# Flamingo block on one core: last group's MLP in other banks, steps of tiles, pairs and chunks, new orders, fillers in the head

## The chip, the core and the metric

One core of a Trainium2 chip runs the whole program. The metric is the device time of one execution in microseconds (us), as the median of several executions. The profile is one such execution, recorded instruction by instruction; its span runs from the first to the last instruction, and its own time is somewhat longer than its span. Engines are called TensorE (PE in the rows, with PEld for its weight loads), VectorE (DVE), ScalarE (ACT), GpSimd (POOL) and SyncE (SP), which here issues transfers.

## What is computed

A gated block over 32 batch items of 128 rows and 128 features: cross attention over 120 context rows with a projection of two linear layers that queries and keys share, then an MLP whose inputs, weights and hidden values are rounded to 8-bit fixed point. Both are added to x, each times the tanh of a gate. Cut to what matters:

```python
def _proj(x, W1, b1, W2, b2):
    h = einsum('bsd,od->bso', x, W1) + b1
    return einsum('bsd,od->bso', h, W2) + b2
def attn(q, k, v1, mask, W1, b1, W2, b2):
    qk = einsum('bqd,bkd->bqk', _proj(q), _proj(k)) / sqrt(128) + mask
    return einsum('bqk,bkd->bqd', softmax(qk), v1)
def ffn(x, w1, b1, w2, b2):        # 128 -> 512 -> 128, quantized_linear rounds x, w, b
    h = relu(fixed_quant(quantized_linear(x, w1, b1)))
    return quantized_linear(h, w2, b2)
x = x + tanh(g_xattn) * attn(layernorm(x), ctx, ctx, mask, ...)   # x: 32 x 128 x 128
x = x + tanh(g_ffn) * ffn(layernorm(x), ...)
```

## The kernel before

One tile is one batch item, 128 x 128. The 32 tiles are taken in nine groups of 2, 4, 4, 4, 4, 4, 4, 4 and 2 tiles (`TILES`). Everything that a group needs comes in with blocks of one big array (`LOADS`): x (x0 to x8), keys (k0 to k8), values (v0 to v8), the mask, the projection's weights ("a") and the MLP's ("w").

The head folds the two projections into one matrix `Mk` (`fold_mm1`, `fold_cp1`, `fold_mm2`, `fold_cp2`), so that only the keys are projected. Then each group runs through the same stages. Attention: statistics of x on DVE (`stats1`), the root of the variance on POOL (`roots`), normalised x (`xn`, on POOL or DVE), its transpose on TensorE into bank_T (`transpose_x`), a copy on ScalarE (`copy_xT`); the keys times `Mk` into the same bank_T (`project_keys`) and a copy (`copy_keys`); scores into bank_S, row maxima on DVE, exponentials on ScalarE tile by tile, their transpose into bank_A, a copy (`copy_probsT`), the product with the values in bank_A again (`attend`), and the residual on DVE. MLP: `stats2`, `roots`, rounding to bytes (`quantise_pool`, `quantise_dve`), transpose into bank_H[0] and a copy (`transpose_xq`, `copy_xqT`), four hidden chunks of 128 into the four banks bank_H (`hidden`), a relu for each chunk on ScalarE or DVE, the output in bank_O over a base of constants (`mlp_out`), the result on DVE and a store of the group.

All eight PSUM banks are taken: T, S, A, O and the four H. bank_T holds in turn the transposed x and the projected keys, each waiting for the copy of the other.

The order in which an engine takes the steps is a table of numbers, `DUE`: each engine sorts its own steps by them (`schedule`), and its queue is in order. A step is mostly a whole group. `XN_ON_POOL`, `XQ_ON_POOL` and `RELU_ON_ACT` tell how many tiles or chunks of a group go to which engine. `OPENING` matmuls of zeros (`keep_warm`) stand ahead of everything on TensorE, into bank_H[3]; `FILLERS`, more of them further on, is empty.

Of the kernel before, what the change touches and what calls it, by code (L numbers as in the profile page):

```python
# [38 lines left out]
FILLERS = []

DUE = dict(
    fold_mm1=[426],
    spread_gates=[503],
    transpose_x=[650, 1013, 1426, 1803, 2184, 2570, 3071, 3712, 4533],
    fold_mm2=[645],
    project_keys=[790, 821, 1244, 1559, 1941, 2358, 2806, 3386, 4283],
    scores=[912, 1158, 1715, 2025, 2410, 2962, 3597, 4080, 4640],
    transpose_probs=[1070, 1610, 2129, 2527, 3136, 3543, 4026, 4550, 4989],
    attend=[1296, 1846, 2270, 2718, 3298, 3750, 4195, 4698, 5088],
    fold_base=[1494],  # L50
    transpose_xq=[2112, 2675, 3109, 3684, 4167, 4613, 5006, 5373, 5655],
# [1 line left out]
    mlp_out=[2614, 3174, 3838, 4406, 4862, 5142, 5395, 5666, 5918],
    copy_xT=[729, 1093, 1495, 1877, 2254, 2673, 3282, 4015, 4597],
    gate=[757],
    copy_ident=[789],
    copy_keys=[861, 942, 1356, 1696, 2114, 2491, 3001, 3532, 4355],
    negate_mask=[896],
    exponentials=[1018, 1544, 1963, 2304, 2792, 3381, 3864, 4389, 4895],
    copy_probsT=[1144, 1750, 2198, 2616, 3225, 3643, 4121, 4625, 5037],  # L60
    scale_weights=[1180],
    copy_base=[1926],
    copy_xqT=[2168, 2743, 3332, 3757, 4235, 4682, 5129, 5471, 5753],
    relu0=[2455, 2944, 3587, 4064, 4540, 4839, 5300, 5582, 5850],
    relu2=[2545, 3112, 3700, 4178, 0, 4971, 5414, 5696, 5921],
    relu1=[2581, 3055, 3807, 4284, 4731, 5072, 5357, 5639, 5885],
    relu3=[0, 3169, 0, 0, 0, 0, 0, 0, 0],
    stats1=[420, 617, 785, 1026, 1373, 1556, 1801, 2829, 3063],
    fold_cp1=[520],
    fold_cp2=[751],  # L70
    normalise_dve=[0, 915, 0, 0, 0, 0, 2504, 3286, 0],
    row_maxima=[986, 1275, 1931, 2272, 2739, 3337, 3793, 4252, 4773],
    reciprocals=[1157, 1770, 2353, 2820, 3147, 3588, 4047, 4765, 5129],
    residual=[1504, 2012, 2401, 2960, 3418, 3874, 4333, 4817, 5203],
    stats2=[1686, 2141, 2563, 3156, 3662, 4056, 4634, 4932, 5345],
    split_base=[2116],
    relu_dve3=[2362, 0, 3596, 4186, 4502, 5137, 5429, 5647, 5905],
    quantise_dve=[0, 2530, 0, 0, 0, 0, 0, 0, 5519],
    result=[2700, 3522, 3981, 4568, 5063, 5279, 5557, 5839, 6020],
    relu_dve2=[0, 0, 0, 0, 4437, 0, 0, 0, 0],  # L80
    roots=[521, 766, 1005, 1287, 1660, 1760, 1860, 2197, 2298, 2711, 3113, 3304, 3810, 4092, 4204, 4782, 5080, 5446],
    normalise_pool=[600, 875, 1114, 1487, 2025, 2398, 2811, 3404, 4304],
    widen_weights=[1387],
    quantise_pool=[1939, 2570, 2941, 3490, 3920, 4390, 4892, 5190, 5524],
    rstd1=[521, 766, 1005, 1387, 1487, 2304, 2825, 3327, 3887],
    rstd2=[1760, 2586, 2925, 3427, 3786, 4156, 4646, 5127, 5556],
    relu_dve0=[2395, 3042, 3646, 4067, 4557, 4860, 5142, 5580, 5848],
    relu_dve1=[2431, 3099, 3760, 4181, 4727, 4973, 5198, 5637, 5883],
# [654 lines left out]
```

## Time and profile before

| | |
|---|---|
| median of three executions | 65.33 us (65.17 to 65.5) |
| the profiled execution, its own time | 65.13 us |
| its span | 63.3 us |
| TensorE busy | 56.2 us (89%) |
| VectorE busy | 49.6 us (78%) |
| ScalarE busy | 49.1 us (77%) |
| GpSimd busy | 46.4 us (73%) |
| bytes moved | 9.08 MB |

Busy times are sums of records. Records of one engine overlap a little at their ends (a matmul of 128 columns is recorded with 0.22 us and the next starts 0.06 us after it), so a price of a step is better read from the chain of waits, which goes from start to start. The granted clock of TensorE is a share of its full speed: 1.00 is 2.4 GHz, 0.50 is 1.2 GHz. A few matmul records are missing.

### The profile page before, as it was taken

What the parts mean: (1) busy time and instruction counts of PE and PEld (TensorE: products, weight loads), DVE (VectorE), ACT (ScalarE), POOL (GpSimd) and SP (SyncE); (2) the same over time, 40 slices, a digit from 0 to 9 for tenths busy, and PEclk for the clock granted to TensorE, in tenths of its full rate; (3) what the DMA queues carried; (4) which work ended last, traced back from release to release, by engine and by line L of the source; (5) the groups of instructions that cost most, each with busy time, mean ns of one, the idle gap of its engine ahead of it and who ended that gap; (6) DMA issues with size and microseconds to landing.
All of it is one profiled execution on the core that took longest, in us unless ns stands there. A gap on an engine that the chain in (4) does not pass through costs nothing.

```text
span 63.3 us, 1540 instructions
## 1 busy us (share of the span) xinstructions
PE 56.2 (89%) x476; PEld 44.7 (71%) x481; DVE 49.6 (78%) x210; ACT 49.1 (77%) x137; POOL 46.4 (73%) x96
## 2 busy tenths in 40 slices
PE   3995799897899999999999999999999979898720
PEld 3994447574488887994998599797878867547410
DVE  4798465569977997969996998999996996974730
ACT  0900626994987999999999999999997993969700
POOL 5969789989999989989969908979907979430000
PEclk9999955899999999999999999999999999999998
DMA  0899999999995000002000040040004004214042
GB/s 0 218 303 331 374 405 420 421 427 416 417 414 198 15 0 5 0 0 88 0 10 0 0 160 5 0 166 5 0 0 167 9 0 166 113 53 166 10 166 83
DMA packets 3466, 9.08 MB, mean 143 GB/s; under 512 B 385, under 2 KB 1026, under 8 KB 3458
## 3 DMA queue, kind: packets, MB, share of 16 engines
q1 hardware_dynamic: 3312, 8.85, 37.2%
q10 hardware_dynamic: 146, 0.13, 0.6%
q8 instruction: 4, 0.07, 0.4%
q14 instruction: 4, 0.03, 0.1%
HBM read 6.88 MB, written 2.10 MB: 142 GB/s over the span
## 4 chain that ended last, share of the span: by engine, by line
PE 51%; ACT 28%; DMA 9%; another core or an unknown queue 2%; SPq 2%; issue 2%; DVE 1%; ACTq 1%
ACT h L580 10%; PE bank_S L439 10%; PE bank_A L455 9%; DMA feed_sb<-in_feed 9%; PE bank_T L416 8%; ACT pr L559 7%; PE bank_O L496 7%; PE bank_H L481 5%; PE bank_T L429 5%; PE bank_A L448 4%; ACT xaT L553 2%; ACT prT L566 2%; PE bank_H L470 2%; SPq L312 2%
## 5 line engine op out<-in xcount | busy, mean ns | idle before, releaser
L349 POOL TENSOR_TENSOR rs<-ve,half 128x4 f32<-128x4 f32 (+1 forms) x18 | 16.9, 940 | 7.7 <-DVE nm L605 7.7
L580 ACT ACTIVATE h<-bank_H,fb_q 128x512 int8<-128x512 f32 (+1 forms) x27 | 16.5, 648 | 2.5 <-remote 1.5
L365 POOL TENSOR_SCALAR xq<-feed_sb,nm,rs 128x128 int8<-128x128 f32 x30 | 13.2, 454 | 0.6 <-POOL rs L349 0.2
L600 DVE BATCH_NORM_STATS2 st<-feed_sb 128x6 f32<-128x256 f32 x32 | 12.2, 418 | 1.4 <-DMA feed_sb<-in_feed 1.4
L559 ACT ACTIVATE pr<-sc,mn 128x120 f32<-128x120 f32 x32 | 12.3, 397 | 0.5 <-DVE mn L647 0.5
L357 POOL TENSOR_SCALAR xn<-feed_sb,nm,rs 128x128 f32<-128x128 f32 x28 | 12.2, 446 | 0.3
L659 DVE SCALAR_TENSOR_TENSOR feed_sb<-bank_A,rec,feed_sb 128x128 f32<-128x128 f32 x32 | 9.1, 342 | 2.3 <-PE bank_A L455 2.1
L439 PEld LDWEIGHTS bank_S<-kpT,xaT 128*128 128x128 f32 x64 | 8.7, 200 | 2.2 <-issue 1.7
L455 PE MATMUL bank_A<-feed_sb,prT 120*128 120x128 f32 x64 | 9.1, 281 | 0.3 <-ACT prT L566 0.3
L439 PE MATMUL bank_S<-kpT,xaT 128*128 128x120 f32 x64 | 9.2, 286 | 0.2 <-ACT xaT L553 0.2
L496 PE MATMUL bank_O<-w_q,h 128*128 128x128 bf16 x128 | 9.1, 219 | 0.2
L553 ACT ACTIVATE xaT<-bank_T 128x512 f32<-128x512 f32 (+1 forms) x9 | 5.0, 554 | 5.1 <-PE bank_T L429 5.1
L647 DVE CUSTOM_DVE_ANT_0 sc<-bank_S,mask_neg 128x120 f32<-128x120 f32 x32 | 7.2, 277 | 2.1 <-PE bank_S L439 2.1
L455 PEld LDWEIGHTS bank_A<-feed_sb,prT 120*128 120x128 f32 x64 | 7.9, 191 | 1.1 <-ACT prT L566 0.7
L690 DVE SCALAR_TENSOR_TENSOR y_sb<-bank_O,tg_out,feed_sb 128x512 f32<-128x512 f32 (+1 forms) x9 | 6.2, 689 | 3.0 <-PE bank_O L496 3.0
L416 PE MATMUL bank_T<-feed_sb,Mk 128*128 128x480 f32 (+1 forms) x16 | 8.2, 595 | 0.3 <-ACT xaT L553 0.2
L496 PEld LDWEIGHTS bank_O<-w_q,h 128*128 128x128 bf16 x128 | 7.5, 98 | 0.7 <-ACT h L580 0.7
L481 PE MATMUL bank_H<-xqT,w_q 128*128 128x512 bf16 (+1 forms) x31 | 7.3, 352 | 0.3
L559 ACT ACTIVATION_READ_ACCUMULATOR pr<-sc,mn 128x1 f32 x32 | 6.5, 202 | 0.0
L682 DVE TENSOR_SCALAR h<-bank_H,fb_q 128x512 int8<-128x512 f32 (+1 forms) x9 | 6.0, 682 | 0.1
L548 ACT ACTIVATE kpT<-bank_T,wk_neg 128x480 f32<-128x480 f32 (+1 forms) x8 | 5.0, 629 | 1.2 <-PE bank_T L416 1.1
L429 PE MATMUL bank_T<-ident,xn 128*128 128x128 f32 x32 | 5.6, 297 | 0.4 <-ACT kpT L548 0.4
(72 smaller groups left out, 80.4 us busy)
## 6 DMA issues: line engine op xcount, KB each, us to landing
feed_sb<-in_feed SPq DMA_DIRECT2D x3, 752.0 KB, 10.4
out_y<-y_sb SPq DMA_DIRECT2D x7, 256.0 KB, 2.0
feed_sb<-in_feed SPq DMA_DIRECT2D x2, 496.0 KB, 10.0
feed_sb<-in_feed SPq DMA_DIRECT2D x1, 624.0 KB, 12.8
feed_sb<-in_feed SPq DMA_DIRECT2D x1, 514.0 KB, 7.3
feed_sb<-in_feed SPq DMA_DIRECT2D x2, 256.0 KB, 4.7
feed_sb<-in_feed SPq DMA_DIRECT2D x1, 512.0 KB, 9.3
feed_sb<-in_feed SPq DMA_DIRECT2D x1, 504.0 KB, 14.0
```

The costliest lines, as they stand in the source:

```text
L349: nc.gpsimd.tensor_tensor(rs[:, cols], ve[:, cols], half[:, 0:cols.stop - cols.start], ALU.pow).then_inc(rs_done, 1)
L357: nc.gpsimd.tensor_scalar(xn[g % RING][:, tile(j)], x_of(g, j), nm1[:, of(g, j, 1)], rs[:, root_cols(1, g, j)], ALU.add, ALU.mult).then_in ...
L365: nc.gpsimd.tensor_scalar(low_byte(xq16[g % RING], tile(j)), x_of(g, j), nm2[:, of(g, j, 1)], rs[:, root_cols(2, g, j)], ALU.add, ALU.mult ...
L416: nc.tensor.matmul(bank_of_keys(g)[:, cols(g, K)], Mk[:, :], fed(f"k{g}"), start=True, stop=True).then_inc(kp_ready, 1)
L439: mm = nc.tensor.matmul(bank_S[:, j * K:(j + 1) * K], xaT[g % RING][:, tile(j)], kpT[g % RING][:, j * K:(j + 1) * K], start=True, stop=True)
L455: mm = nc.tensor.matmul(bank_A[:, tile(j)], prT[g % RING][:, tile(j)], v_of(g, j), start=True, stop=True)
L481: nc.tensor.matmul(bank_H[c][:, cols(g)], w1_q[:, c * P:(c + 1) * P], xqT[g % RING][:, cols(g)], start=True, stop=True).then_inc(h_ready, 1)
L496: mm = nc.tensor.matmul(bank_O[:, tile(j)], h16[g % RING][:, at].bitcast(BF16), w2_q[:, c * D:(c + 1) * D], start=False, stop=(j == TILES[ ...
L559: nc.scalar.activation(pr[i][:, j, :], sc[i][:, j, :], ACT.Exp, scale=-1.0, bias=mn[:, of(g, j, 1)], accum_out=den[:, of(g, j, 1)]).then_i ...
L580: nc.scalar.activation(low_byte(h16[g % RING], hcols(c, g)), bank_H[c][:, cols(g)], ACT.Relu, bias=fb1_q[:, c:c + 1]).then_inc(h_act[c], 1)
L600: nc.vector.bn_stats(st[:, at:at + 6], x_pair(g, j)).then_inc(st_done, 1)
L659: nc.vector.scalar_tensor_tensor(out=x_of(g, j), in0=bank_A[:, tile(j)], scalar=rec[:, of(g, j, 1)], in1=x_of(g, j), op0=ALU.mult, op1=ALU ...
```

## The change

What is computed and loaded stays. The change has these parts.

- Steps become smaller. Normalised and rounded tiles are single steps, with a letter per tile for the engine (`XN`, `XQ`; P is POOL, V is DVE): 23 of 32 xn tiles on POOL where it was 28, 26 of 32 xq tiles where it was 30. Scores, transposed probabilities, attention, row maxima, exponentials and residual go in pairs of tiles; hidden and output in chunks, with the base apart (`out_base`); `RELU` names the engine of each chunk (26 on ScalarE, 10 on DVE; 27 and 9 before).
- The last group's hidden chunks 0 and 1 go into bank_A and bank_S, its chunks 2 and 3 into bank_H[0] and bank_H[1], its output into bank_T.
- Buffers: xn and kpT have a place for every tile; scores and probabilities rotate in eight pairs. Some shared semaphores are split.
- The gate's product moves from bank_O to bank_S; the fillers write bank_O.
- 25 opening matmuls instead of 30, then fillers of 26, 2, 6, 4 and 4 at five places of the head.
- All of `DUE` is new, and so the order of every engine. The constants of POOL stand behind its fill of h16.

```diff
-OPENING = 30
-FILLERS = []
+OPENING = 25
+FILLERS = [26, 2, 6, 4, 4]
...
-RELU_ON_ACT = [3, 4, 3, 3, 2, 3, 3, 3, 3]
+XN = 'PPVPPPVPVVPPPVPPPPPVPPVPVPVPPPPP'
+XQ = 'PPPPVPPVPPPPPVPVVPPPPPPPPPPPVPPP'
+RELU = ['AAAV', 'AAVV', 'AAVA', 'AAAV', 'VAAA', 'AAVA', 'AAVA', 'AAVA', 'AAAV']
...
-    hidden=[2222, 2857, 3438, 3956, 4314, 4786, 5253, 5535, 5813],
+    hidden0=[310, 510, 640, 790, 1000, 1180, 1280, 1380, 1470],
+    hidden1=[370, 520, 680, 830, 1050, 1220, 1320, 1440, 1480],
...
+        def turn(c, g):
+
+            return C * g + c if g < LAST else C * g + c - 2
+
+        def hidden_ps(c, g):
+            bank = (bank_A, bank_S)[c] if g == LAST and c < 2 else bank_H[turn(c, g) % MLP_BANKS]
+            return bank[:, 0:TILES[g] * D]
+
+        def out_ps(g):
+            return (bank_O if g < LAST else bank_T)[:, 0:TILES[g] * D]
...
             def keep_warm(n):
                 for _ in range(n):
-                    nc.tensor.matmul(bank_H[3][:, 0:P], zeros_h[:, :], zeros_h[:, :], start=True, stop=True)
+                    nc.tensor.matmul(bank_O[:, P:2 * P], zeros_h[:, :], zeros_h[:, :], start=True, stop=True)
...
-            def scores(g):
-                pe.wait_ge(xT_out, g + 1)
-                if g == 0:
-                    pe.wait_ge(kp_out, 1)
-                else:
+            def scores(p):
+                g = GROUP[p]
+                if HALF[p] == 0:
+                    pe.wait_ge(xT_out, g + 1)
+                    pe.wait_ge(kp_out, g + 1)
+                if g and HALF[p] == 0:
                     pe.wait_ge(masked, START[g])
...
+            def hidden(c):
+                def stage(g):
+                    if g == 0:
+                        pe.wait_ge(w1_up, 1)
+                    if g == LAST and c < 2:
+
+                        pe.wait_ge(x2_done, B)
+                    elif turn(c, g) < MLP_BANKS:
+                        pe.wait_ge(kp_out, keys_before(bank_H[turn(c, g)]))
+                    else:
+                        before, of_group = (turn(c, g) - MLP_BANKS) % C, (turn(c, g) - MLP_BANKS) // C
+                        wait_chunk(pe, before, of_group)
+                    pe.wait_ge(xqT_out, g + 1)
+                    nc.tensor.matmul(hidden_ps(c, g), w1_q[:, c * P:(c + 1) * P], xqT[g % RING][:, cols(g)],
+                                     start=True, stop=True).then_inc(h_up[c], 1)
+                return stage
...
+            def mlp_out(c):
+                def stage(g):
                     wait_chunk(pe, c, g)
+                    added[g] += 1
+                    bank = out_ps(g)
                     for j in range(TILES[g]):
                         at = slice(c * N + j * D, c * N + (j + 1) * D)
-                        mm = nc.tensor.matmul(bank_O[:, tile(j)], h16[g % RING][:, at].bitcast(BF16),
+                        mm = nc.tensor.matmul(bank[:, j * D:(j + 1) * D], h16[g % RING][:, at].bitcast(BF16),
                                               w2_q[:, c * D:(c + 1) * D], start=False,
-                                              stop=(j == TILES[g] - 1 and c == C - 1))
-                mm.then_inc(o_ready, 1)
+                                              stop=(j == TILES[g] - 1 and added[g] == C))
+                    if added[g] == C:
+                        mm.then_inc(o_ready, 1)
+                return stage
```

TensorE's queue in the head before, from the opening matmuls to the probabilities of group 0. A name's last digit is its buffer (group modulo four) or its H bank.

```order
L382 MATMUL bank_H3<-zeros_h 128x128 x30
L389 MATMUL bank_H1<-feed_sb 128x129
L399 MATMUL bank_O<-row_sb,ones 128x2
L393 MATMUL bank_H2<-Wc2,Wc 128x128
L394 MATMUL bank_H1<-bc,Wc2 128x1
L429 MATMUL bank_T<-ident,xn_0 128x128 x2
L416 MATMUL bank_H0<-feed_sb,Mk 128x240
L416 MATMUL bank_T<-feed_sb,Mk 128x480
L439 MATMUL bank_S<-kpT_0,xaT_0 128x120 x2
L429 MATMUL bank_T<-ident,xn_1 128x128 x4
L448 MATMUL bank_A<-ident,pr_0 120x128 x2
```

Here the matmuls of zeros stand at the start alone. The same stretch of TensorE's queue after the change:

```order
L423 MATMUL bank_O<-zeros_h 128x128 x25
L437 MATMUL bank_H1<-feed_sb 128x129
L423 MATMUL bank_O<-zeros_h 128x128 x26
L441 MATMUL bank_H2<-Wc2,Wc 128x128
L443 MATMUL bank_H1<-bc,Wc2 128x1
L448 MATMUL bank_S<-row_sb,ones 128x2
L481 MATMUL bank_T<-ident,xn 128x128 x2
L470 MATMUL bank_H0<-feed_sb,Mk 128x240
L423 MATMUL bank_O<-zeros_h 128x128 x2
L470 MATMUL bank_T<-feed_sb,Mk 128x480
L495 MATMUL bank_S<-kpT,xaT_0 128x120 x2
L423 MATMUL bank_O<-zeros_h 128x128 x6
```

Fillers now stand behind the first weight product, ahead of the keys of group 1 and behind the scores of group 0; the gate's small product moved behind the second weight product.

ScalarE's queue in the head before, from behind the copy of xT of group 1 to the copy of xT of group 3 (`mp_8`, `fb2_8` and `w1_q` are the scaling of the MLP's weights, `pr` the exponentials):

```order
L566 ACTIVATE prT_0<-bank_A,tg 120x256
L532 ACTIVATE mp_8<-feed_sb 128x1028
L534 ACTIVATE fb2_8<-row_sb 1x128
L536 ACTIVATE w1_q<-mp_8 128x512
L548 ACTIVATE kpT_2<-bank_T,wk_neg 128x480
L553 ACTIVATE xaT_2<-bank_T 128x512
L559 ACTIVATE pr_1,den<-sc_1,mn 128x120 x4
L548 ACTIVATE kpT_3<-bank_T,wk_neg 128x480
L566 ACTIVATE prT_1<-bank_A,tg 120x512
L553 ACTIVATE xaT_3<-bank_T 128x512
```

The four exponentials of group 1 are one piece behind xT of group 2. The same stretch of ScalarE's queue after the change (`pr` is numbered by pairs there), up to what stands ahead of the copy of xT of group 3:

```order
L614 ACTIVATE mp_8<-feed_sb 128x1028
L616 ACTIVATE fb2_8<-row_sb 1x128
L618 ACTIVATE w1_q<-mp_8 128x512
L645 ACTIVATE prT_0<-bank_A,tg 120x256
L628 ACTIVATE kpT<-bank_T,wk_neg 128x480
L638 ACTIVATE pr_1,den<-sc_1,mn 128x120 x2
L633 ACTIVATE xaT_2<-bank_T 128x512
L638 ACTIVATE pr_2,den<-sc_2,mn 128x120 x2
L622 CAST base_h<-bank_O 64x128
L628 ACTIVATE kpT<-bank_T,wk_neg 128x480
L645 ACTIVATE prT_1<-bank_A,tg 120x512
L599 CAST ident_h<-ident 128x128
```

The scaling moved ahead of the probabilities of group 0, the exponentials of group 1 are split around xT of group 2, and the copies of base and identity moved in.

TensorE's queue at the end before, from the hidden chunks of the last full group (names without numbers of buffers but for h):

```order
L481 MATMUL bank_H<-xqT,w_q 128x512 x4
L470 MATMUL bank_H<-ident_h,xq_0 128x128 x2
L491 MATMUL bank_O<-base_h,units_h 128x128 x4
L496 MATMUL bank_O<-w_q,h_3 128x128 x16
L481 MATMUL bank_H<-xqT,w_q 128x256 x4
L491 MATMUL bank_O<-base_h,units_h 128x128 x2
L496 MATMUL bank_O<-w_q,h_0 128x128 x8
```

Group 7's four chunks go as one piece and the last group's come behind group 7's output. After the change, from the first hidden chunk of the same group:

```order
L549 MATMUL bank_H<-xqT,w_q 128x512
L575 MATMUL bank_O<-w_q,h_2 128x128 x16
L533 MATMUL bank_H<-ident_h,xq_0 128x128 x2
L549 MATMUL bank_H<-xqT,w_q 128x512 x3
L549 MATMUL bank_A<-xqT,w_q 128x256
L549 MATMUL bank_S<-xqT,w_q 128x256
L563 MATMUL bank_O<-base_h,units_h 128x128 x4
L549 MATMUL bank_H<-xqT,w_q 128x256 x2
L575 MATMUL bank_O<-w_q,h_3 128x128 x16
L563 MATMUL bank_T<-base_h,units_h 128x128 x2
L575 MATMUL bank_T<-w_q,h_0 128x128 x8
```

Group 6's output (h_2) moved between group 7's chunks, and all four hidden chunks of the last group stand ahead of group 7's output.

## Rows read from the trace of the kernel before

**Rows 1.** Stretches: start:end length, busy us PE, PEld, DVE, ACT, POOL, granted clock, DMA.

```profile
8.20:11.60 3.40, 3.40 (x12) 2.00 (x10) 2.48 (x12) 1.76 (x7) 3.07 (x7) 0.50 1.01 412
...
17.70:43.90 26.20, 26.03 (x228) 22.58 (x232) 23.39 (x117) 25.50 (x75) 22.66 (x42) 1.00 0.16 60
43.90:55.90 12.00, 11.23 (x127) 9.03 (x127) 10.69 (x35) 10.39 (x28) 8.37 (x17) 1.00 0.18 68
55.90:61.20 5.30, 3.97 (x44) 2.43 (x40) 3.13 (x5) 3.31 (x7) 0.20 (x1) 1.00 0.27 100
```

**Rows 2.** ScalarE's timeline in the head: start, duration, what, [wait before it <- releaser].

```profile
9.50 0.66 ACT L548 ACTIVATE kpT<-bank_T,wk_neg 128x480 f32<-128x480 f32 x1 [1.14 <-PE bank_T L416]
10.67 0.40 ACT L559 ACTIVATE pr<-sc,mn 128x120 f32<-128x120 f32 x1 [0.51 <-DVE mn L647]
...
15.55 0.60 ACT L553 ACTIVATE xaT<-bank_T 128x512 f32<-128x512 f32 x1 [0.81 <-PE bank_T L429]
...
19.40 0.60 ACT L553 ACTIVATE xaT<-bank_T 128x512 f32<-128x512 f32 x1 [0.63 <-PE bank_T L429]
```

**Rows 3.** TensorE's timeline in the head, opening matmuls and second weight product.

```profile
0.98 3.38 PE L382 MATMUL bank_H<-zeros_h 128*128 128x128 bf16 x30 [0.98 <-POOL zeros_h L328]
...
5.86 0.49 PE L393 MATMUL bank_H<-Wc 128*128 128x128 f32 x2 [0.66 <-DVE Wc L627]
```

**Rows 4.** Chain of waits, in order of time: start, us, what (f32 matmuls count twice).

```profile
7.84 1.62 PE bank_T L416 x2
9.46 0.86 PE bank_S L439 x4
...
10.67 0.78 ACT pr L559 x4
...
12.43 0.95 ACT mp L532
...
20.26 0.87 PE bank_T L416 x2
...
34.63 0.81 PE bank_T L416 x2
...
35.49 0.81 PE bank_H L481 x3
...
36.74 0.89 PE bank_S L439 x8
37.62 0.22 PE bank_H L470 x4
37.85 0.44 PE bank_T L429 x4
38.29 0.89 PE bank_A L455 x8
...
39.41 0.89 PE bank_O L496 x16
```

**Rows 5.** The end: TensorE's timeline (first row), then the chain of waits.

```profile
55.93 1.04 PE L481 MATMUL bank_H<-xqT,w_q 128*128 128x512 bf16 x4
...
56.35 1.85 ACT h L580 x3
...
59.86 0.37 ACT h L580
...
60.72 0.48 DVE y_sb L690
```

**Rows 6.** Timelines of POOL and DVE, rounded tiles on either engine.

```profile
25.61 1.40 POOL L365 TENSOR_SCALAR xq<-feed_sb,nm,rs 128x128 int8<-128x128 f32 x3
39.75 1.31 POOL L365 TENSOR_SCALAR xq<-feed_sb,nm,rs 128x128 int8<-128x128 f32 x3
...
25.58 0.34 DVE L616 TENSOR_SCALAR xn<-feed_sb,st,rs 128x128 f32<-128x128 f32 x1
25.83 0.41 DVE L672 TENSOR_SCALAR xq<-feed_sb,st,rs 128x128 int8<-128x128 f32 x1
```

More of the change, by code:

```diff
@@ L37 @@
+XN = 'PPVPPPVPVVPPPVPPPPPVPPVPVPVPPPPP'
+XQ = 'PPPPVPPVPPPPPVPVVPPPPPPPPPPPVPPP'
+RELU = ['AAAV', 'AAVV', 'AAVA', 'AAAV', 'VAAA', 'AAVA', 'AAVA', 'AAVA', 'AAAV']
+KEYS_IN_H = 1
+MLP_BANKS = 4
+XQ_BANK = 'H0'
+LOADS = ['a', 'x0', 'm k0', 'x1', 'k1 v0', 'x2', 'k2 x3', 'w', 'v1 x4 k3', 'x5 v2', 'k4 x6 v3',
+         'k5 x7 v4', 'k6 x8 v5', 'k7 v6', 'k8 v7 v8']
 ACT_LOADS = [0]
-OPENING = 30
-FILLERS = []
+OPENING = 25
+FILLERS = [26, 2, 6, 4, 4]
 DUE = dict(
[L42 to L51, printed above, removed]
-    hidden=[2222, 2857, 3438, 3956, 4314, 4786, 5253, 5535, 5813],
[L53 to L88, printed above, removed]
-)
@@ L92 @@
-class Share(list):
-    def before(self, g):
-        return sum(self[:g])
+    fold_mm1=[10],
+    keep_warm0=[15],
+    fold_mm2=[20],
+    spread_gates=[30],
+    transpose_x=[40, 80, 140, 210, 320, 440, 580, 730, 920],
+    project_keys=[50, 60, 120, 170, 240, 350, 530, 650, 840],
+    keep_warm1=[55],
+    scores=[70, 100, 110, 190, 200, 250, 300, 360, 420, 540, 570, 660, 690, 860, 890, 1010],
+    keep_warm2=[75],
+    transpose_probs=[90, 160, 180, 280, 290, 400, 410, 550, 560, 670, 700, 850, 870, 1020, 1030, 1200],
@@ new lines, in transpose_probs, with attend @@
+            def transpose_probs(p):
+                for t in (2 * p, 2 * p + 1):
+                    pe.wait_ge(exp_done, t + 1)
+                    if t == 2 * p and p and HALF[p] == 0:
+                        pe.wait_ge(x2_done, START[GROUP[p]])
+                    mm = nc.tensor.transpose(bank_A[0:K, tile(t)], pr[p % PR_RING][:, t % 2, :], ident[:, :])
+                mm.then_inc(pT_ready, 1)
+            def attend(p):
+                g = GROUP[p]
+                if HALF[p] == 0:
+                    pe.wait_ge(pT_out, g + 1)
+                    wait_block(pe, f"v{g}")
+                for t in (2 * p, 2 * p + 1):
+                    mm = nc.tensor.matmul(bank_A[:, tile(t)], prT[g % RING][:, tile(t)], v_of(t),
@@ L504, in _ @@
                      transpose_probs=transpose_probs, attend=attend, transpose_xq=transpose_xq,
-                     hidden=hidden, mlp_out=mlp_out)
+                     out_base=out_base, **{f"hidden{c}": hidden(c) for c in range(C)},
+                     **{f"mlp_out{c}": mlp_out(c) for c in range(C)})
         @block.scalar
@@ L571, in copy_xqT @@
                 nc.scalar.copy(xqT[g % RING][:, cols(g)], low_byte(xqT_ps, cols(g))).then_inc(xqT_out, 1)
+            begun = []
             def relu(c):
                 def stage(g):
-                    act.wait_ge(h_ready, C * g + c + 1)
-                    if g == 0 and c == 0:
+                    act.wait_ge(h_up[c], g + 1)
+                    if not begun:
                         act.wait_ge(quantd, 3)
```

431 lines of the change are left out of this document (241 added, 190 removed).

## Prediction, before the changed kernel was run

> **What bounds the kernel now.** I read the stretches first, then the waits of ScalarE in the head, then the chain of waits, and last the waits at the end. [rows 1] cut the run by what limits it. Between 17.70 and 43.90 TensorE is busy 26.03 of 26.20 us and ScalarE 25.50: both are full, DVE has 2.81 us left and POOL 3.54. So nothing in this stretch gets shorter unless TensorE's or ScalarE's work does, and the change takes almost none away. What can be won is how early this full stretch begins and how much idle time follows it. In 8.20 to 11.60 the granted clock is 0.50, that is 1.2 GHz, while TensorE is busy all the time; before and after it is 1.00 (2.4 GHz). [rows 2] show what that costs ScalarE: between its first copy of the head and the one at 19.40 it waits 1.14 (keys of group 1), 0.51 (row maxima of group 0), 0.81 and 0.63 (transposes of groups 2 and 3), 3.09 us in all. At the end both have gaps: in the last 5.30 us of [rows 1] TensorE is busy for 3.97 and ScalarE for 3.31.
>
> **The sum's frame.** The profiled execution took 65.13 us, span 63.3; the median of the runs shown is 65.33, 0.2 more. In [rows 4] one whole group of four tiles costs TensorE: projection 0.81, hidden layer 0.86 (the row's 0.81 holds three of the four matmuls, one record is missing; I add the 0.05 of waiting ahead of it), scores 0.89, transposed xq 0.22, transposed x 0.44, transposed probabilities 0.44 as well (same count and size), attention 0.89 to 0.95, base 0.22 (like the xq row), output 0.89. From the projection of group 4 at 20.26 to the end, the steps left add up by these prices to 36.9 us (projections 3.66, scores 4.84, probabilities 2.86, attention 5.98, x 1.98, xq 1.76, hidden 6.9, base 1.77, output 7.13). The last result starts at 60.72 [rows 5], just behind TensorE, so TensorE idles about 3.5 us behind 20.26, nearly all of it after 43.9. Both kernels have these 36.9 us; the change can win only ahead of them or out of the 3.5.
>
> **Head: fillers.** The opening matmuls go at 3.38/30 = 0.113 us each [rows 3]. Five fewer open, so the first weight product can start up to 0.5 us earlier if its block is there. Then 26 fillers run where TensorE waited 0.66 us for DVE [rows 3]: at the opening's pace 2.9 us, at 2.4 GHz half of it, 1.5 us. From about 4.4, with the first few at the low clock, they end near 6.0 instead of leaving TensorE free at 5.86. I price that delay at 0.15 us, and it is hidden, because DVE's next step that wants the product still has the statistics of group 1 in front of it. Bounds: 0 and 1.2 us (all at the low clock). What the fillers buy: TensorE stays at work in the time before 8.2, and the later 2, 6, 4 and 4 fillers fill its waits up to 15. If the clock stays up, the projection of group 1 costs 0.81 in place of 1.62 and the scores of group 0 0.44 in place of 0.86 [rows 4]; 1.23 us, all on the chain, since the projection starts when its keys land (7.84) in both kernels and the exponentials of group 0 hang on the row maxima behind it. I take 1.2; bounds 0 and 1.23.
>
> **Head: order.** ScalarE's wait of 0.81 goes: the new order puts the exponentials of the first pair of group 1 (two tiles, 0.78 in [rows 4]) between the keys and xT of group 2, just where it waited. I take 0.8 (0.4 to 0.81). The wait of 0.63 shrinks: the copies of base and identity move ahead of it, and half of group 1's transposed probabilities (0.22) leave TensorE's queue just ahead of the transposes that it waits for. I take about half, 0.35 (0 to 0.63). That makes 2.35. Next late is the load of the MLP weights: their scaling on ScalarE (at 12.43, [rows 4]) would be reached 1.2 us and one copy earlier, near 11, and no row says when the block landed. I hold back 0.25 for that (bounds 0 and 1.4). **Head: -2.1 us.**
>
> **Middle: pairs, single tiles, chunks.** TensorE's work is the same. One relu moves from ScalarE to DVE (1.85/3 = 0.62 on ScalarE [rows 5], taken as the same on DVE), and 9 tiles of xn and xq move from POOL to DVE (0.34 to 0.41 by record; the second in [rows 6] starts 0.25 behind the first, so 0.3 each). Five of them fall in the head, where DVE waits; four and the relu, 1.8 us, in the stretch where DVE has 2.81 us left. Cover: that idle time. Cost if it is gone: 1.8. I take 0. The new TensorE order has 133 rows for 90, so it can stop at more places; with both engines full in [rows 1], a late input goes straight to the end. I followed each row of TensorE's new order with the prices above from 18.1 on: the inputs come from ScalarE and DVE 0.1 to 1 us before they are wanted, and one wait of 0.25 is left, on xn of group 4. **Middle: 0** (0 to +1.8). The banks of group 8 (its first two hidden chunks in the attention's banks, its output in that of x) act only in the tail.
>
> **Tail.** From the start of the last full group's hidden chunks, 55.93, to the end of the last result, 60.72 + 0.48, is 5.27 us [rows 5], of which TensorE works 3.07 (hidden 0.86, xq 0.11, base 0.22, output 0.89, and 0.99 for the half group). In the new order the output of group 6 (0.89) also stands behind that point, so it fills TensorE's wait, and the half group's relus no longer queue for the chunk banks. ScalarE's queue from there, with 0.6 for a relu and 0.37 for a half one [rows 5]: a relu left over from group 6, one of group 7, some 0.3 of waiting for the transposed xq, its copy (as a half relu), two relus, three half relus, together 4.2; then the last two matmuls (0.11), the result (0.48) and hand-overs, 1.0: 5.2 us with 3.96 of TensorE's work. Waiting falls from 2.2 to 1.2. I take **-1.0** (0 to -1.6). The out DMA behind it is the same 128 KB.
>
> **Sum:** 65.13 - 2.1 + 0 - 1.0 = 62.0 against the profiled execution; 62.2 against the median.
>
> **One rule against the change.** In [rows 6] three POOL tiles take 1.40 us beside two DVE tiles and 1.31 without: 0.09 for two. The Trainium skill (SBUF — State Buffer, "Who interferes with whom") says that a DVE tensor_scalar in a two-port mode locks GpSimd out of their shared ports for the whole instruction; by it each of DVE's tiles would hold POOL up for its full 0.34. The rows show an eighth to a seventh of that here, so the sum goes by them. The full price is the third rival below.
>
> **Rivals.**
> - *The clock falls all the same.* The head's work is still short steps with hand-overs between. Then 1.2 is lost, and the order's share is left: 65.13 - 1.15 - 0.8 = 63.2, against the median 63.4. For it: the clock fell while TensorE was still doing weight products and transposes. Against it: 42 fillers in just those waits. The Trainium skill (TensorE: Matmul & The Clock Gate, Part 4) says that transposes do not count as busy as matmuls do; by that the clock hangs on the fillers and the fp32 matmuls, and this rival gains. No row here parts the two.
> - *DVE becomes the bound of the middle.* Its 2.81 us are waits for others that stay, and the 1.8 come on top: 62.2 + 1.8 = 64.0.
> - *POOL is held up by DVE's tiles in the head.* Five more at 0.34 are 1.7 us on the transposes of group 4: 62.2 + 1.6 = 63.8. Against it stand the 0.09 above.
> - *The steps wait for each other (slower).* TensorE's queue is in order; hidden chunks, halves of the scores and of the attention now stand between steps of other groups, and each waits on a relu or a row maximum. 43 more places at which it can stop; at 0.08 us each the gain of 3.1 is gone (3.4 lost), and from there it is slower than before. At 0.1 each it is 62.2 + 4.3 = 66.5, my price for this case. Against it: TensorE is full in [rows 1] with the same kinds of step.
>
> **How the numbers follow.** Forecast 62.2: 0.55. Clock falls: 0.17. DVE: 0.11. POOL: 0.05. Steps wait: 0.12. A measurement of this kernel can tell about 0.5%, 0.33 us. The first four are faster by more, but where DVE or the clock cost more than I allow (0.07 of their 0.33) the time lands within 0.5%. So faster 0.82, same 0.07, slower 0.11. Low end: 62.2 less the good bounds, 0.25 (weights) + 0.28 (third wait of the head) + 0.6 (tail) and some 0.45 of the 1.5 us that TensorE idles between 43.9 and 55.93, which the sum leaves as they are: 60.6. The high end takes in the clock, DVE and POOL and some of both, 64.8.
>
> **What would show it.** Right: granted clock 1.00 from 8 to 12; projection of group 1 at 0.81; that of group 4 starting near 18.1; TensorE full from 16 to 49; from the last full group's hidden chunks to the last result near 5.2 us with a transposed xq and an output inside. Wrong: a stretch at 0.50 in the head; ScalarE waiting for the MLP weights; waits of TensorE for relus or of the row maxima for DVE between 18 and 45.

## The result and the profile after

The changed kernel took 62.59 us (61.97 to 63.28, four executions), the kernel before beside it 65.41 (65.17 to 65.67): a ratio of 0.954, interval 0.945 to 0.962. The forecast was 62.2, with 60.6 to 64.8 as its range. The profiled execution took 62.7 us, its span 60.9. In later runs the kernel before also had executions near 64.0 beside those at 64.6 to 65.9; against the faster ones alone the changed kernel, run again, stands at 0.977 (0.967 to 0.987), and no trace of them was kept.

Busy times and the chain, from the page of the changed kernel:

```profile
PE 56.6 (93%) x518; PEld 47.5 (78%) x518; DVE 52.5 (86%) x220; ACT 48.8 (80%) x136; POOL 42.8 (70%) x87
...
PE 90%; DVE 2%; ACT 1%; issue 1%; POOL 0%; POOLq 0%
```

The chain that ended last now runs over TensorE for 90% of the span.

The stretches of [rows 1] in the changed kernel, with the same columns; the last one ends with its last result:

```profile
8.20:11.60 3.40, 3.26 (x23) 2.28 (x24) 3.08 (x15) 2.61 (x9) 3.02 (x6) 1.00 1.02 417
17.70:43.90 26.20, 26.13 (x231) 23.16 (x229) 25.79 (x126) 25.53 (x82) 21.38 (x40) 1.00 0.14 51
43.90:55.90 12.00, 11.90 (x134) 9.25 (x134) 10.54 (x33) 10.92 (x24) 6.78 (x13) 1.00 0.24 89
55.90:58.50 2.60, 2.08 (x33) 1.72 (x30) 2.00 (x4) 1.74 (x5) 0.00 (x0) 1.00 0.27 101
```

The granted clock stays at 1.00 (2.4 GHz) where it was 0.50. The middle is as full as it was, and DVE is full too: 25.79 of 26.20, from 23.39. From 43.90 to 55.90 TensorE's idle time fell from 0.77 to 0.10.

TensorE's timeline in the head, which answers to [rows 3] and the start of [rows 4] (start, duration, line, what):

```profile
4.29 2.29 PE L423 MATMUL bank_O<-zeros_h 128*128 128x128 bf16 x26
6.42 0.44 PE L441 MATMUL bank_H<-Wc 128*128 128x128 f32 x2
...
8.22 1.04 PE L470 MATMUL bank_T<-feed_sb,Mk 128*128 128x480 f32 x2
9.10 0.60 PE L495 MATMUL bank_S<-kpT,xaT 128*128 128x120 f32 x4
...
19.04 1.04 PE L470 MATMUL bank_T<-feed_sb,Mk 128*128 128x480 f32 x2
```

The fillers end at 6.58, so the second weight product starts at 6.42 where it was 5.86, and the projection of group 1 at 8.22 where it was 7.84. It then takes 0.88 from start to start, in place of 1.62.

ScalarE's timeline in the head, which answers to [rows 2]:

```profile
9.30 0.66 ACT L628 ACTIVATE kpT<-bank_T,wk_neg 128x480 f32<-128x480 f32 x1 [0.69 <-PE bank_T L470]
10.06 0.40 ACT L638 ACTIVATE pr<-sc,mn 128x120 f32<-128x120 f32 x1
...
14.93 0.60 ACT L633 ACTIVATE xaT<-bank_T 128x512 f32<-128x512 f32 x1
...
18.30 0.60 ACT L633 ACTIVATE xaT<-bank_T 128x512 f32<-128x512 f32 x1
```

The waits of 0.51, 0.81 and 0.63 are gone from these copies and exponentials; the forecast had the second go and the third shrink. Yet the copy of group 3 comes at 18.30, only 1.1 us sooner.

The end, which answers to [rows 5]: the timeline, TensorE's rows and then DVE's:

```profile
55.52 0.27 PE L549 MATMUL bank_A<-xqT,w_q 128*128 128x256 bf16 x1
55.65 0.27 PE L549 MATMUL bank_S<-xqT,w_q 128*128 128x256 bf16 x1
...
56.20 1.06 PE L575 MATMUL bank_O<-w_q,h 128*128 128x128 bf16 x16
57.09 0.27 PE L563 MATMUL bank_T<-base_h,units_h 128*128 128x128 f16 x2
57.20 0.78 PE L575 MATMUL bank_T<-w_q,h 128*128 128x128 bf16 x8
...
57.29 0.75 DVE L772 SCALAR_TENSOR_TENSOR y_sb<-bank_O,tg_out,feed_sb 128x512 f32<-128x512 f32 x1 [0.41 <-PE bank_O L575]
58.02 0.48 DVE L772 SCALAR_TENSOR_TENSOR y_sb<-bank_T,tg_out,feed_sb 128x256 f32<-128x256 f32 x1
```

The half group's first hidden chunks now run into bank_A and bank_S ahead of the output of group 7 (56.20), and its own output (57.20) runs beside the result of group 7 (57.29) instead of behind it.

### The profile page after: what moved, and what is told of

It is laid out like the page before. It is cut to its first block, busy times and chain, and to the rows that moved or that the text cites. A ratio compares the mean times of both kernels' runs of the same rounds, so it can differ in the third digit from the quotient of the medians.

```text
span 60.9 us, 1645 instructions
## 1 busy us (share of the span) xinstructions
PE 56.6 (93%) x518; PEld 47.5 (78%) x518; DVE 52.5 (86%) x220; ACT 48.8 (80%) x136; POOL 42.8 (70%) x87
## 2 busy tenths in 40 slices
DMA packets 3466, 9.08 MB, mean 149 GB/s; under 512 B 385, under 2 KB 1026, under 8 KB 3458
## 4 chain that ended last, share of the span: by engine, by line
PE 90%; DVE 2%; ACT 1%; issue 1%; POOL 0%; POOLq 0%
PE bank_A L513 12%; PE bank_S L495 12%; PE bank_H L549 11%; PE bank_O L575 11%; PE bank_T L470 11%; PE bank_O L423 9%; PE bank_A L504 7%; PE bank_T L481 6%; PE bank_H L533 4%; PE bank_O L563 3%; DVE y_sb L772 2%; ACT pr L638 1%; PE bank_H L437 1%; PE bank_H L470 1%; PE bank_O L456 1%
## 5 line engine op out<-in xcount | busy, mean ns | idle before, releaser
L663 ACT ACTIVATE h<-bank_H,fb_q 128x512 int8<-128x512 f32 (+1 forms) x24 | 14.9, 655 | 0.4 <-PE bank_H L549 0.4
L404 POOL TENSOR_SCALAR xq<-feed_sb,nm,rs 128x128 int8<-128x128 f32 x26 | 11.5, 454 | 0.5
L549 PE MATMUL bank_H<-xqT,w_q 128*128 128x512 bf16 (+1 forms) x34 | 11.2, 360 | 0.0
L396 POOL TENSOR_SCALAR xn<-feed_sb,nm,rs 128x128 f32<-128x128 f32 x23 | 10.4, 455 | 0.3
L513 PEld LDWEIGHTS bank_A<-feed_sb,prT 120*128 120x128 f32 x64 | 8.4, 191 | 0.4
L470 PE MATMUL bank_T<-feed_sb,Mk 128*128 128x480 f32 (+1 forms) x16 | 7.6, 559 | 0.0
L423 PE MATMUL bank_O<-zeros_h 128*128 128x128 bf16 x67 | 6.7, 272 | 1.0 <-POOL zeros_h L366 1.0
L423 PEld LDWEIGHTS bank_O<-zeros_h 128*128 128x128 bf16 x67 | 6.1, 129 | 1.7 <-POOL zeros_h L366 1.0
L764 DVE TENSOR_SCALAR h<-bank_H,fb_q 128x512 int8<-128x512 f32 (+1 forms) x10 | 6.8, 691 | 0.2 <-PE bank_H L549 0.2
L645 ACT ACTIVATE prT<-bank_A,tg 120x512 f32<-120x512 f32 (+1 forms) x9 | 5.7, 638 | 0.3 <-PE bank_A L504 0.3
```

Source lines behind the costliest of these rows:

```text
L396: nc.gpsimd.tensor_scalar(xn[:, t * D:(t + 1) * D], x_of(t), nm1[:, t:t + 1], root_of(1, t), ALU.add, ALU.mult).then_inc(xn_pool, 1)
L404: nc.gpsimd.tensor_scalar(low_byte(xq16[g % RING], tile(t)), x_of(t), nm2[:, t:t + 1], root_of(2, t), ALU.add, ALU.mult).then_inc(xq_pool, 1)
L423: nc.tensor.matmul(bank_O[:, P:2 * P], zeros_h[:, :], zeros_h[:, :], start=True, stop=True)
L470: nc.tensor.matmul(bank_of_keys(g)[:, cols(g, K)], Mk[:, :], fed(f"k{g}"), start=True, stop=True).then_inc(kp_ready, 1)
L513: mm = nc.tensor.matmul(bank_A[:, tile(t)], prT[g % RING][:, tile(t)], v_of(t), start=True, stop=True)
L549: nc.tensor.matmul(hidden_ps(c, g), w1_q[:, c * P:(c + 1) * P], xqT[g % RING][:, cols(g)], start=True, stop=True).then_inc(h_up[c], 1)
```

## Where the time went, in three pieces

Three points cut every run: the start of the projection of group 1 (P1), that of group 4 (P4), and the end of the last result. They are read from TensorE's timeline and DVE's last row of each profiled execution; W is the start of the second weight product.

| kernel | W | P1 | P1 to P4 | P4 to end | median us (lowest to highest) |
|---|---|---|---|---|---|
| before | 5.86 | 7.84 | 12.26 | 41.10 | 65.41 (65.17 to 65.67) |
| changed | 6.42 | 8.22 | 10.82 | 39.46 | 62.59 (61.97 to 63.28) |
| e1, no fillers | 5.94 | 7.82 | 10.89 | 39.55 | 63.12 (62.4 to 65.96) |
| e2, 10 first fillers | 5.55 | 9.08 | 11.84 | 39.55 | 64.15 (62.51 to 64.61) |
| e3, before with fillers | 6.90 | 8.40 | 11.25 | 41.10 | 64.6 (64.55 to 64.7) |
| e4, gate early | 6.06 | 7.50 | 10.84 | 39.42 | 62.86 (61.97 to 64.2) |
| e5, old banks | 6.57 | 8.37 | 10.82 | 40.90 | 63.68 (63.3 to 64.28) |
| e7, five tiles on POOL | 6.58 | 8.38 | 10.82 | 39.67 | 62.97 (62.49 to 63.02) |
| e8, gate later | 6.86 | 8.56 | 10.80 | 39.49 | 62.85 (62.16 to 63.05) |
| e9, before, fillers, banks | 5.82 | 7.80 | 11.40 | 41.12 | 64.22 (63.89 to 64.61) |
| e10, gate early, 18 fillers | 5.61 | 7.71 | 10.97 | 39.51 | 62.42 (62.2 to 62.82) |
| e11, changed again | 6.63 | 8.43 | 10.83 | 39.56 | 63.03 (62.18 to 63.22) |
| e12, gate early again | 6.12 | 7.57 | 10.81 | 39.53 | 62.34 (62.04 to 64.55) |

Against before, the end moved by 2.70 us: +0.38 in P1, -1.44 from P1 to P4, -1.64 from P4 to the end. The two later pieces hardly vary among kernels that agree in them (10.80 to 10.97 with the new order and a full clock), so a part of the change is read from its own piece, however far the medians scatter. P1 does vary: the same kernel has 8.22 and, in e11, 8.43, so its 0.38 is that of one execution.

## Experiments on the head

**e1: no fillers.**

```diff
-OPENING = 25
-FILLERS = [26, 2, 6, 4, 4]
+OPENING = 30
+FILLERS = []
```

> The changed kernel with 30 opening matmuls and no fillers. Theory: the fillers hold the granted clock at 1.00 through the head, but the first 26 also delay the second weight product from 5.9 to 6.6 us. Without them that product starts near 5.9 again (0.6 to 0.7 earlier), a stretch at 0.50 comes back between about 8 and 12, and the projection of group 1 and the scores of group 0 cost 1.2 us more: net +0.5, about 63.1 us. Rival A (the clock does not matter on this path, only the delay does): -0.6, about 62.0. Rival B (the clock is worth its full 1.2 and the delay is hidden): 63.8.

Measured: 63.12. The median is the theory's, the trace is not: in the profiled execution (62.4) the clock stayed up without fillers, and W (5.94) and P1 (7.82) were early. Two of the other three had a mean granted clock of 0.972 and took 63.1; the last took 65.96 with a clock of 1.0, and why is open. The medians differ by 0.5 us, but the executions overlap, so what the fillers buy in the median is not settled. Where the clock holds without them, they cost 0.4 us of P1.

**e2: 10 first fillers in place of 26.**

```diff
-FILLERS = [26, 2, 6, 4, 4]
+FILLERS = [10, 2, 6, 4, 4]
```

> The changed kernel with 10 instead of 26 fillers behind the first weight product. Theory: those 26 run for 2.1 us, most of them at the low clock, and hold up the second weight product, so that 16 fewer let it start near 5.9 in place of 6.6; if the other work still holds the clock, the kernel gains 0.5: about 62.1 us. Rival (the 26 are what holds the clock): a stretch at 0.50 in the head and about 63.1 us, as without any fillers.

Its stretch of 8.20 to 11.60, columns as above:

```profile
8.20:11.60 3.40, 3.40 (x14) 2.16 (x14) 1.45 (x5) 1.03 (x2) 3.08 (x6) 0.56 1.02 417
```

TensorE's timeline there:

```profile
7.90 1.17 PE L470 MATMUL bank_H<-feed_sb,Mk 128*128 128x240 f32 x2 [1.06 <-DVE Mk L710]
9.08 1.91 PE L470 MATMUL bank_T<-feed_sb,Mk 128*128 128x480 f32 x2
```

DVE's timeline ahead of `Mk`:

```profile
6.62 0.76 DVE L681 BATCH_NORM_STATS2 st<-feed_sb 128x6 f32<-128x256 f32 x2 [1.11 <-DMA feed_sb<-in_feed]
```

TensorE waited 1.06 ahead of the projection of group 0, and the clock was at half speed in what followed: P1 to P4 took 11.84 in place of 10.82. But the wait itself came from a late load: DVE, whose queue has the statistics of group 1 ahead of `Mk`, stood 1.11 us for the x of group 1, and those statistics start at 6.62 where they start at 5.82 in the changed kernel. So this trace shows the clock low behind a long wait, and not that the 16 missing fillers alone brought it down. The counts speak for the fillers: three of the four executions here have a mean clock of 0.969 to 0.972 (the fourth, at 62.51, has 1.0), two of four in e1, and 9 of the 31 executions of the kernel before that ran beside e1 to e12 lie below 0.98. With 26 or 18 first fillers none of 52 does; e6, left out here, has stops of its own further on.

**e3: the kernel before, with the fillers alone.**

```diff
-OPENING = 30
-FILLERS = []
+OPENING = 25
+FILLERS = [26, 2, 6, 4, 4]
...
+    keep_warm0=[430],
+    keep_warm1=[800],
+    keep_warm2=[920],
+    keep_warm3=[1100],
+    keep_warm4=[1250],
```

> The kernel before with 25 opening matmuls and the same fillers at the same places, its orders and banks untouched. Theory: the clock stays at 1.00, which brings the exponentials of group 0 about 0.6 us forward after the delay of the second weight product; ScalarE's waits of 0.81 and 0.63 behind it stay, being of the order: about 64.8 us, 0.6 below the kernel before. Rival A (fillers carry most of the gain): 63 us. Rival B (the delay eats it all): 65.4 us or more.

Its stretch from P1 to P4, columns as above:

```profile
8.40:19.65 11.25, 10.79 (x78) 7.86 (x76) 8.98 (x47) 9.47 (x29) 10.96 (x21) 1.00 1.02 413
```

ScalarE's timeline in it:

```profile
15.11 0.60 ACT L558 ACTIVATE xaT<-bank_T 128x512 f32<-128x512 f32 x1 [0.81 <-PE bank_T L434]
...
18.96 0.60 ACT L558 ACTIVATE xaT<-bank_T 128x512 f32<-128x512 f32 x1 [0.63 <-PE bank_T L434]
```

Measured: 64.6, as expected. From P1 to P4 it takes 11.25, the kernel before 12.26: the clock is worth 1.01 there. What is left to the new order is 11.25 to 10.82, 0.43 us. The old order's waits of 0.81 and 0.63 on ScalarE are still here, at the full clock. The same piece in the changed kernel:

```profile
8.22:19.04 10.82, 10.62 (x75) 7.99 (x76) 9.72 (x50) 9.50 (x28) 9.74 (x18) 1.00 1.02 417
```

Idle time of TensorE falls from 0.46 to 0.20, but these busy times bound nothing: 1.43 and 1.27 us of them are fillers, and the changed order without fillers (e1) takes 10.89 for the piece. The copies of xT tell more. That of group 2 comes 6.71 behind P1 in both kernels, so the wait of 0.81 ahead of it was worth nothing there; from it to the copy of group 3 it takes 3.37 in place of 3.85. The chain of waits of e3 in this stretch:

```profile
15.11 0.60 ACT xaT L558
15.71 1.51 ACT pr L564 x8
...
17.26 0.33 PE bank_A L453
```

And that of the changed kernel, all on TensorE from the first of these rows to the second:

```profile
14.27 0.63 PE bank_T L481 x4
...
17.82 0.44 PE bank_T L481 x4
```

In e3 the last of TensorE's transposed probabilities waits for the last of the four exponentials of group 1, which all stand behind the copy. With two of them ahead of it the chain leaves ScalarE, and TensorE's own work sets the pace before the whole 0.81 is won.

**e4 and e12: the gate's product ahead of the first fillers, its tanh behind the first copy of x** (one kernel, on two chips).

```diff
-    spread_gates=[30],
+    spread_gates=[12],
...
-    gate=[10],
+    gate=[25],
```

> The changed kernel with the gate's small product ahead of the 26 fillers and its tanh on ScalarE behind the first copy of xT, as it stood in the kernel before. Theory: in the changed kernel the copy of xT of group 0 waits behind the gate on ScalarE (7.69 where it was 6.85), and with it bank_T, so that the projection of group 1 starts at 8.22 and not when its keys land; undone, it starts 0.3 us earlier and the kernel takes about 62.3 us. Rival (the second weight product alone sets the head): no change, 62.6 us.

> The changed kernel with only the gate moved ahead of the first fillers (tanh behind the first copy), for a median beside the other two. Theory (0.36 us less between the second weight product and the projection of group 1): 62.2 to 62.4. Rival (the spread of the clock covers it): 62.6 to 62.9.

TensorE's timeline in e4:

```profile
4.60 1.62 PE L423 MATMUL bank_O<-zeros_h 128*128 128x128 bf16 x26
6.06 0.44 PE L441 MATMUL bank_H<-Wc 128*128 128x128 f32 x2
...
7.50 1.02 PE L470 MATMUL bank_T<-feed_sb,Mk 128*128 128x480 f32 x2
```

From W to P1 it takes 1.44 (e12: 1.45), the changed kernel 1.80: the gate's place costs 0.36. In both profiled executions the fillers also ran at the full pace, 1.6 us for 26. The medians are 62.86 and 62.34; the changed kernel has 62.59 and, beside the second of them, 63.03. So the 0.36 is shown in the piece and not in the median.

**e8: the gate later, behind the first transposes.**

```diff
-    spread_gates=[30],
+    spread_gates=[45],
...
-    gate=[10],
+    gate=[25],
```

> The changed kernel, but the gate's product and its tanh stand behind the first transpose of x and its copy on TensorE and ScalarE. Theory (the gate ahead of that copy holds bank_T, so that the projection of group 1 starts at 8.22 and not when its keys have landed): the copy starts 0.3 to 0.5 us sooner, the projection of group 1 about 0.3 us sooner, and the end 0.2 to 0.4 us sooner, 62.2 to 62.4 in the median. Rival (the fillers and the slow opening set that place, not the gate): no change, 62.6.

Missed: P1 came at 8.56, not sooner. The product now stood on TensorE between those transposes and the projection of group 0; from W to P1 it still took 1.70, 0.10 less than in the changed kernel. The theory that bank_T alone was held was too narrow: the gate costs TensorE's queue its time in either place between W and P1.

**e10: the gate early and 18 first fillers.**

```diff
-FILLERS = [26, 2, 6, 4, 4]
+FILLERS = [18, 2, 6, 4, 4]
...
-    spread_gates=[30],
+    spread_gates=[12],
...
-    gate=[10],
+    gate=[25],
```

> The changed kernel with the gate's product ahead of the first fillers, its tanh behind the first copy, and 18 fillers there in place of 26. From the start of the projection of group 1 to the end the runs with a full clock all took 50.3 us; with 18 fillers the projection starts at 7.2 to 7.5 (8.22 in the changed kernel). Theory (the clock stays full with 18): 61.6 to 62.0 in the median, faster than both kernels. Rival (18 are too few to hold it): a stretch at half the clock in some executions, median 62.8 or more.

**e11: the changed kernel again, beside it.**

> The changed kernel itself, on the chip of these runs: 62.6, single executions from 62.0 to 63.3 by the place where the clock rises under the first 26 fillers.

TensorE's timeline in e10:

```profile
5.61 0.44 PE L441 MATMUL bank_H<-Wc 128*128 128x128 f32 x2
7.09 0.67 PE L470 MATMUL bank_H<-feed_sb,Mk 128*128 128x240 f32 x2 [0.27 <-DVE Mk L710]
7.71 1.02 PE L470 MATMUL bank_T<-feed_sb,Mk 128*128 128x480 f32 x2
```

DVE's timeline ahead of the folded matrix `Mk`:

```profile
5.80 0.77 DVE L681 BATCH_NORM_STATS2 st<-feed_sb 128x6 f32<-128x256 f32 x2 [0.30 <-DMA feed_sb<-in_feed]
```

Measured: 62.42, six executions from 62.2 to 62.82; the changed kernel beside it 63.03, 62.18 to 63.22. The full clock held, yet the 61.6 to 62.0 were missed: W was early, but DVE had waited 0.30 for the x of group 1, whose statistics stand ahead of the folded matrix, and so P1 came at 7.71. Against the kernel before the two stand at 0.975 (0.968 to 0.981) and 0.977 (0.967 to 0.987), so no gain of e10 over the changed kernel is shown.

## Experiments on the end and the middle

**e5: the change with the last group in its old banks.**

```diff
-            return C * g + c if g < LAST else C * g + c - 2
+            return C * g + c
...
-            bank = (bank_A, bank_S)[c] if g == LAST and c < 2 else bank_H[turn(c, g) % MLP_BANKS]
+            bank = bank_H[turn(c, g) % MLP_BANKS]
...
-            return (bank_O if g < LAST else bank_T)[:, 0:TILES[g] * D]
+            return bank_O[:, 0:TILES[g] * D]
```

> The changed kernel, but the last group's hidden chunks stay in the four H banks and its output in bank_O. Theory (the banks carry part of the tail's gain): the last output then has to wait for the result of the group before, which ends at about 58.0 us in the changed kernel's profile, and then takes its matmuls (about 0.5) and its own result (0.48): +0.6 to +0.9 us, 63.2 to 63.5 in the median. Rival (the chunks alone carry it): within 0.2 us of the changed kernel's 62.59.

The timeline at its end, DVE, TensorE, DVE:

```profile
58.03 0.75 DVE L767 SCALAR_TENSOR_TENSOR y_sb<-bank_O,tg_out,feed_sb 128x512 f32<-128x512 f32 x1 [0.41 <-PE bank_O L570]
...
58.84 0.29 PE L558 MATMUL bank_O<-base_h,units_h 128*128 128x128 f16 x2 [0.85 <-DVE y_sb L767]
...
59.61 0.48 DVE L767 SCALAR_TENSOR_TENSOR y_sb<-bank_O,tg_out,feed_sb 128x256 f32<-128x256 f32 x1 [0.83 <-PE bank_O L570]
```

Measured: 63.68, more than either side expected; from P4 to the end 40.90, that is 1.44 more than with the new banks and only 0.20 less than before. TensorE waits 0.85 for the result of group 7 before it may write bank_O, and DVE 0.83 for TensorE.

**e9: the kernel before with the fillers of e3 and the new banks.**

```diff
+            bank = bank_H[c] if g < LAST else (bank_A, bank_S, bank_H[0], bank_H[1])[c]
...
+            return (bank_O if g < LAST else bank_T)[:, 0:TILES[g] * D]
...
+                    elif g == LAST and c < 2:
+                        pe.wait_ge(x2_done, B)
+                    elif g == LAST:
+                        wait_chunk(pe, c - 2, g - 1)
...
+                elif g == LAST:
+                    pe.wait_ge(kp_out, G)
+                    pe.wait_ge(xT_out, G)
```

> The kernel before with the fillers (which alone took 64.6) and with the last group's banks as in the change: hidden chunks 0 and 1 in bank_A and bank_S, 2 and 3 in bank_H[0] and bank_H[1], output in bank_T; whole steps and the old order stay. Theory (banks and order only work together): the half group's hidden chunks still stand behind the output of group 7 on TensorE, and its last relu on ScalarE, at 59.86 in the kernel before, still sets the end: within 0.2 us of 64.6. Rival (the banks alone carry the tail's gain of 1.4): 63.2 to 63.4.

Its timeline at the end, TensorE, ScalarE, DVE:

```profile
56.64 1.36 PE L517 MATMUL bank_O<-w_q,h 128*128 128x128 bf16 x16
...
57.83 0.27 PE L499 MATMUL bank_A<-xqT,w_q 128*128 128x256 bf16 x1
...
58.87 0.48 ACT L601 ACTIVATE h<-bank_H,fb_q 128x256 int8<-128x256 f32 x1
...
59.84 0.48 DVE L711 SCALAR_TENSOR_TENSOR y_sb<-bank_T,tg_out,feed_sb 128x256 f32<-128x256 f32 x1 [0.66 <-PE bank_T L517]
```

From P4 to the end it takes 41.12, e3 without the banks 41.10: the banks alone bring nothing. The half group's hidden chunks stand behind the output of group 7, and its last relu, at 58.87, sets the end. (The median, 64.22, is 0.4 below e3's; in the profile P4 comes 0.45 sooner, at 19.20 in place of 19.65.) With e5: order and steps without the banks -0.20, banks without them 0, both -1.64.

**e6: whole groups of hidden chunks and outputs in the new order**, with one relu moved accordingly; here two of the seven rows and the relu's:

```diff
-    hidden1=[370, 520, 680, 830, 1050, 1220, 1320, 1440, 1480],
+    hidden1=[310, 510, 640, 790, 1000, 1180, 1280, 1380, 1470],
...
-    mlp_out0=[380, 810, 990, 1080, 1160, 1310, 1390, 1530, 1590],
+    mlp_out0=[500, 820, 990, 1100, 1210, 1330, 1420, 1550, 1600],
...
-    relu3=[0, 0, 540, 0, 670, 710, 760, 800, 0],
+    relu3=[0, 0, 515, 0, 670, 710, 760, 800, 0],
```

> The changed kernel, but a group's four hidden chunks stand in a row at the place of the first one, and its four output chunks in a row at the place of the last one; on ScalarE one relu moves ahead accordingly. Theory (the interleaved chunks let TensorE work without holes between 43.9 and the end, which gave 1.64 us): +1.0 to +1.6 us, 63.6 to 64.2, with 1 us or more of TensorE's idle time back in the stretch from 43 us on, waiting for relus. Rival (the other steps in pairs and the new order carry it): at most +0.3 us, 62.9.

TensorE's timeline in it:

```profile
33.95 0.39 PE L549 MATMUL bank_H<-xqT,w_q 128*128 128x512 bf16 x1 [0.88 <-ACT h L663]
35.67 1.03 PE L549 MATMUL bank_H<-xqT,w_q 128*128 128x512 bf16 x2 [1.33 <-DVE h L764]
36.50 1.81 PE L470 MATMUL bank_T<-feed_sb,Mk 128*128 128x480 f32 x2
```

Measured: 73.67, ten us beyond what either side expected. In five places TensorE stops 0.6 to 1.3 us in the middle of the hidden chunks until relus free the banks, and the projection behind the longest stop takes 1.81, as at half the clock. These stops make 4.7 us; where the rest of the 11 us went is open. So the run doesn't undo the chunks' share of the end, as meant; it shows that whole groups of chunks do not fit at these places of the new order. The share of the chunks against that of the order stays open.

**e7: five rounded tiles back on POOL.**

```diff
-XQ = 'PPPPVPPVPPPPPVPVVPPPPPPPPPPPVPPP'
+XQ = 'PPPPPPPPPPPPPPPPPPPPPPPPPPPPVPPP'
```

> The changed kernel, but five rounded tiles of the middle (4, 7, 13, 15, 16) are made on POOL, not on DVE: DVE has 5 x 0.41 = 2.1 us less in a stretch where it is busy 25.79 of 26.2 us, POOL 5 x 0.45 = 2.3 us more where it is busy 21.38. Theory (DVE's extra work is hidden behind TensorE): within 0.2 us of 62.59. Rival (DVE has become a bound beside TensorE): 0.5 to 1.0 us faster, 61.6 to 62.1. Third case (POOL has no room at these places): 0.5 us or more slower.

Its stretch in the middle:

```profile
17.70:43.90 26.20, 26.07 (x229) 22.99 (x228) 24.83 (x121) 25.26 (x80) 23.55 (x45) 1.00 0.16 59
```

DVE has 0.96 us less in it, POOL 2.17 more, and nothing is won: 62.97, and 39.67 from P4 to the end, 0.21 longer than in the changed kernel. DVE, full as it looks, is no bound that this run shows; POOL took the tiles on in the same run, so a small gain on DVE could be hidden by it.

## Why the forecast held, and where it didn't

**Forecast and sum.** 62.2 against 62.59; for the profiled executions the working gave -3.1, and the end moved by -2.70. The head gave half of what was forecast, the end more: 1.0 too little and 0.6 too much. That the total came so near is in part luck, as the two misses have opposite signs.

**Fillers' clock: right for the profiled execution, a little large.** Forecast -1.2; -1.01 by e3 against before, and 1.02 by e2 against the changed kernel. The clock fell in the profiled execution of before. Of the 31 others the 9 with a mean clock below 0.98 took 64.8 to 65.91, the 22 above it 63.87 to 65.62, so what share of the median's 2.82 us the clock has stays open.

**Fillers' delay: the first step that failed.** The words were "I price that delay at 0.15 us, and it is hidden", and "the projection starts when its keys land (7.84) in both kernels". W came 0.56 later and P1 0.38. The cover was real but small: with W late, the old order gets from W to P1 in 1.50 (e3), so that 0.48 of before's 1.98 is cover; the changed order, with the gate between, needs 1.80 and leaves 0.18. The upper bound of 1.2 held what happened; the value taken was too near the lower end, as most of the fillers ran slowly. In e6, whose head is that of the changed kernel, 26 fillers took 1.64 us, and there the delay is hidden as forecast: W comes at 5.66 and P1 at 7.78, when the keys land:

```profile
7.78 1.07 PE L470 MATMUL bank_T<-feed_sb,Mk 128*128 128x480 f32 x2 [0.15 <-DMA feed_sb<-in_feed]
```

**Head's order: the step that cost most.** "I take 0.8" and "about half, 0.35" credited ScalarE's waits to the end; 0.43 came. ScalarE's waits did vanish where I said. But taking 0.78 of exponentials out from behind a copy shortens the chain only until TensorE's own queue sets it; that queue I had followed from 18.1 on and not in the head. By e3 the order's gain all lies between the copies of groups 2 and 3 (3.85 to 3.37), where TensorE then works without a break. The 0.25 held back for the weights wasn't needed: their scaling starts at 11.31 without a wait. In sum the head gave -1.06 (P4 from 20.10 to 19.04) in place of -2.1, and the projection of group 4 starts at 19.20 in the chain where I had said near 18.1.

**Middle: right.** TensorE 26.13 of 26.20; e7 speaks for the tiles on DVE being covered. On the rule against the change: the mean POOL tile of xq takes 454 ns in both kernels, that of xn 446 before and 455 after, beside 15 DVE tiles instead of 6.

```profile
L404 POOL TENSOR_SCALAR xq<-feed_sb,nm,rs 128x128 int8<-128x128 f32 x26 | 11.5, 454 | 0.5
...
L396 POOL TENSOR_SCALAR xn<-feed_sb,nm,rs 128x128 f32<-128x128 f32 x23 | 10.4, 455 | 0.3
```

The Trainium skill (SBUF — State Buffer, "Who interferes with whom") says that a DVE instruction in a two-port mode and a GpSimd instruction block each other, the second for the whole of the first. Nine more blocks of 0.34 over these 49 tiles would add some 0.06 us to the mean (an estimate from the rows); it moved by at most 0.009, so no such block shows here.

**Tail: right in kind, too small.** Forecast -1.0; -1.64 from P4 on. From the last full group's hidden chunks, the first of which starts at 53.45, to the end took 5.05, forecast 5.2. The rest, about half a microsecond, came out of the idle time between 43.90 and 55.93, which the sum had left as it was. (The working puts that idle time at 1.5; [rows 1] show 0.77.) The working named both the banks and the output of group 6 in the right place; that neither is worth more than 0.2 without the other (e5, e9) it did not say.

**Rivals.** The clock fell in three of four executions with 10 fillers and in none with 26 but those of e6. DVE as a bound finds no support in e7, POOL held up by DVE none in the rows above. Steps that wait for each other did not come in the changed kernel; e6 shows what that looks like where it comes.
